# Vision tower on one core: pixels in six chunks with own semaphores, and the last join done by TensorE in tiles of 128 tokens

## What was changed

It has several parts. Pixels are loaded in six chunks of two halves, twelve transfers, each chunk with a semaphore of its own; the token weight is issued second. VectorE takes the even chunks and ScalarE the odd ones; the first products that fill TensorE's time use a zeroed tile rather than the identity; the product that places class token and bias follows the first transposes. In attn0 the second fold of the slice logits takes the place of some filling products. In ffn0 the middle group of each tile is shifted by VectorE instead of TensorE, the 1e-5 is added as an immediate, and the order around tiles 0 to 2 changes, with three filling products at one place. After attn1 `h` is transposed on TensorE and put into `total` by ScalarE, so the last join holds it already. The spreads of the gates begin one pair earlier, GpSimd adds 12 shares, and the join works in four tiles of 128 tokens and one of 32, adding the last four shares straight from their buffers. The output is stored in token order from one queue. Cut to its core:

```diff
-    NORM_FILL = (4, 8, 6, 13)
+    NORM_FILL = (4, 8, 6, 6)
...
+        WHOLE = T // 128
+        LONG = WHOLE * 128
+        ADDED = 2 * (PAIRS - 2)
...
+        def on_vector(t, p):
+            return pairs[t] > 1 and p == 1
...
-        DISPATCHED = {3: ((0,), (1,), (2,)), 4: ((3,), (4,), (5,)), 5: ((), (6,), (7,)), 6: ((), (8,), (9,)), 7: ((), (10,), (11,))}
+        DISPATCHED = {j: ((), (2 * j - 4,), (2 * j - 3,)) for j in range(2, PAIRS)}
...
+        def chunk(k):
+            c, ih = divmod(k, PATCH // IH)
+            return xin[:, c, ih * ROWS:(ih + 1) * ROWS]
...
-            sp.dma_start(tokw[:, :], tok_W).then_inc(s["tokw_in"], 16)
-            for c in range(C):
-                sp.dma_start(xin[0:P // 2, c, :], xv[c, 0:B // 2]).then_inc(s[f"x_in{c}"], 16)
-            sp.wait_ge(s["x_in2"], 2 * 16)
+            for k in range(NCH):
+                sp.dma_start(chunk(k)[0:P // 2, :], chunk_from(k, 0)).then_inc(s[f"x_in{k}"], 16)
+                if k == 0:
+                    sp.dma_start(tokw[:, :], tok_W).then_inc(s["tokw_in"], 16)
...
-            ov = out.rearrange("b n d -> (b n) d")
-            sp.dma_start(slot_out(ov, 0), slot_in(0)).then_inc(s["stored"], 16)
-            sp.dma_start(ov[(NT - 1) * R:T, :], xn[0:T - (NT - 1) * R, NT - 1, :]).then_inc(s["stored"], 16)
-            sp.wait_ge(s["stored"], 48)
+            tokens = out.rearrange("b n d -> (b n) d")
+            sp.dma_start(tokens[0:LONG, :].rearrange("(g p) d -> p g d", p=128), xn[:, 0:WHOLE, :]).then_inc(s["stored"], 16)
+            sp.wait_ge(s["e_rest"], 1)
+            sp.dma_start(tokens[LONG:T, :], xn[0:T - LONG, WHOLE, :]).then_inc(s["stored"], 16)
+            sp.wait_ge(s["stored"], 32)
...
-            engine.wait_ge(s[f"x_in{c}"], 2 * 16)
+            engine.wait_ge(s[f"x_in{k}"], 2 * 16)
...
-            act.dma_start(xin[P // 2:P, 0, :], xv[0, B // 2:B]).then_inc(s["x_in0"], 16)
-            act.dma_start(rowbias[0:1, :], cls_tok.rearrange("a b d -> a (b d)")).then_inc(s["small_in"], 16)
-            act.dma_start(rowbias[1:2, :], row(tok_b)).then_inc(s["small_in"], 16)
-            for c in range(1, C):
-                act.dma_start(xin[P // 2:P, c, :], xv[c, B // 2:B]).then_inc(s[f"x_in{c}"], 16)
+            for k in range(NCH):
+                act.dma_start(chunk(k)[P // 2:P, :], chunk_from(k, 1)).then_inc(s[f"x_in{k}"], 16)
+                if k == 1:
+                    act.dma_start(rowbias[0:1, :], cls_tok.rearrange("a b d -> a (b d)")).then_inc(s["small_in"], 16)
+                    act.dma_start(rowbias[1:2, :], row(tok_b)).then_inc(s["small_in"], 16)
...
+            for k in range(1, NCH, 2):
+                reorder(k, act, evac, s["re_odd"])
...
+                    if on_vector(t, p):
+                        act.wait_ge(s["u_less"], shifted(t, p, True))
...
+            act.wait_ge(s["h_turned"], 1)
+            act.wait_ge(s["const"], CONSTS)
+            for c0, b_, n in ((0, 2, 2 * FULL), (FIRST, 3, REST)):
+                evac(blocked(total[0:D, c0:c0 + n * HW]), own(bank[b_][0:D, :], n)).then_inc(s["h_sum"], 1)
...
-                    for i in range(2):
-                        c0 = i * (NT // 2) * R
-                        n = T - c0 if i else NT // 2 * R
-                        evac(dispT[0:D, c0:c0 + n], bank[5][i * D:(i + 1) * D, 0:n]).then_inc(s["d_sb"], 1)
+                    act.wait_ge(s["d_zero"], 3)
...
-                                        EPSC[:, 0:1].unsqueeze(1).to_broadcast([P, n, im]), ALU.add).then_inc(s["n_step"], 1)
+                nc.vector.tensor_scalar(nsum[:, t % 2, 0:n, 0:im], nsum[:, t % 2, 0:n, 0:im], EPS, None, ALU.add).then_inc(s["n_step"], 1)
+                meanwhile()
...
                     nc.vector.tensor_reduce(umax[:, t, p, :].rearrange("p (k q) -> p k q", q=2), both_parities(t), AX_X, ALU.max).then_inc(s["u_max"], 1)
+                    if on_vector(t, p):
+                        dve.wait_ge(s["u_max"], u + 1)
+                        if t >= 2:
+                            dve.wait_ge(s["r_ps"], t - 1)
+                        nc.vector.tensor_tensor(by_parity(fe[:, t % 2, p]), both_parities(t),
+                                                umax[:, t, p, :].bitcast(F32).rearrange("p (k q) -> p k q", q=2).unsqueeze(3).to_broadcast([128, HH, 2, S]),
+                                                ALU.subtract).then_inc(s["u_less"], 1)
...
+            norms(1, lambda: slice_attention_max(0, 0))
...
-            nc.vector.tensor_tensor(xn[:, :, :].rearrange("p (b t) d -> p b t d", b=2), h[:, :, :].rearrange("p (b t) d -> p b t d", b=2),
-                                    banks[:, 0:2, 0:NT // 2 * D].rearrange("p b (t d) -> p b t d", d=D), ALU.add).then_inc(s["e_res"], 1)
-
...
+            def first_clock(n):
+                for _ in range(n):
+                    blank = xc[:, 0:2, :].rearrange("p t d -> p (t d)")
+                    mm_(bank[7][:, 0:128], blank, blank)
...
-            keep_clock(7, 3)
-            pe.wait_ge(s["tokwT_sb"], 1)
...
+                if k == 0:
+                    first_rows()
+                    pe.wait_ge(s["tokwT_sb"], 1)
...
+            def tokens_turned():
+                pe.wait_ge(s["h_upd"], 3)
+                for t in range(NT):
+                    last = tr(bank[2 + t // FULL][0:D, t % FULL * P:(t % FULL + 1) * P], h[:, t, :], P)
+                last.then_inc(s["h_turned"], 1)
...
+                if k == 3:
+                    keep_clock(7, 3)
+                    tokens_turned()
...
-            keep_clock(4, 2)
+            pe.wait_ge(s["ws_ps"], 1)
+            fold_logits(1)
...
+                    elif p >= 1 and on_vector(t, p - 1):
+                        pe.wait_ge(s["u_less"], shifted(t, p - 1, True))
...
+                if 0 <= t < NT and p < pairs[t] and not on_vector(t, p):
...
+                    if i == 3:
+                        keep_clock(4, 3)
+                        attention_shift(1, 0)
+                        slices(2)
+                        logits(1, 1)
+                        r(0)
+                    else:
+                        slices(i - 1)
+                        attention_shift(i - 2, 0)
+                        r(i - 3)
+                        logits(i - 2, 1)
...
-            def sums(v, start, stop):
-                for t in range(NT):
-                    for a in range(2):
-                        c0 = t * R + a * HW
-                        last = mm_(bank[t // (NT // 2)][slot_rows(a), t % (NT // 2) * D:(t % (NT // 2) + 1) * D], v[:, c0:c0 + SL],
-                                   twin[:, :], start and t % (NT // 2) == 0, stop and t % (NT // 2) == NT // 2 - 1)
-                return last
+            def sums(v, first, last, weighted=None):
+                for g in range(WHOLE):
+                    if weighted is not None and g % 2 == 0:
+                        pe.wait_ge(s["e_w"], weighted + g // 2 + 1)
+                    done = mm_(bank[0][:, g * D:(g + 1) * D], v[:, g * 128:(g + 1) * 128], twin[:, :], first and g == 0, last and g == WHOLE - 1)
+                if last:
+                    done.then_inc(s["e_fin"], 1)
+                rest = mm_(bank[1][0:T - LONG, 0:D], v[:, LONG:T], twin[:, :], first, last)
+                if last:
+                    rest.then_inc(s["e_fin"], 1)
...
-            pe.wait_ge(s["e_w"], 2 * PAIRS)
-            sums(shares[:, (2 * PAIRS - 2) % SHARES * HALF:(2 * PAIRS - 2) % SHARES * HALF + TP], False, True).then_inc(s["e_fin"], 1)
+            for d in (ADDED, ADDED + 2):
+                c0 = d % SHARES * HALF
+                sums(shares[:, c0:c0 + T], False, d == ADDED + 2, d)
```

More of the change, by code:

```diff
@@ L93, in vit_tower_kernel @@
         SILUS, HIDS, PRODUCTS, SHARES, RING = 4, 8, 5, 4, 5
+        WHOLE = T // 128
+        LONG = WHOLE * 128
+        ADDED = 2 * (PAIRS - 2)
+        assert WHOLE == 4 and T - LONG == 32 and ADDED % SHARES == 0
         silu, hid, product = (region[:, o * HALF:(o + n) * HALF].rearrange("p (a n) -> p a n", a=n)
@@ L265, in vit_tower_kernel, with shifted @@
         block = ctx.enter_context(nc.Block())
+        def on_vector(t, p):
+            return pairs[t] > 1 and p == 1
+        def shifted(t, p, mine):
+            return sum(1 for v in range(t + 1) for q in range(pairs[v]) if on_vector(v, q) == mine and (v, q) <= (t, p))
         def row(v):
@@ L392, in _ @@
             act.wait_ge(s["tokwT_ps"], 1)
-            evac(tokwT[:, :, :], bank[0][:, 0:NCH * D].rearrange("p (k d) -> p k d", k=NCH)).then_inc(s["tokwT_sb"], 1)
-            for k in range(0, NCH, 2):
-                reorder(k, act, evac, s["re_even"])
+            evac(tokwT[:, :, :], bank[2][:, 0:NCH * D].rearrange("p (k d) -> p k d", k=NCH)).then_inc(s["tokwT_sb"], 1)
+            for k in range(1, NCH, 2):
+                reorder(k, act, evac, s["re_odd"])
                 act.wait_ge(s["pix_ps"], k + 1)
@@ L540, in slice_attention_exp @@
                     u = sum(pairs[0:t]) + p
```

(131 more changed lines are left out.)

72 lines of the change are left out of this document (35 added, 37 removed).

## What the kernel has to compute

```python
# x (32,3,64,64), patches of 16x16 -> 16 tokens + 1 class token per image: 544 tokens of 64
h = concat(cls_tok, einsum('bnk,ek->bne', patchify(x, 16), tok_W) + tok_b)
h = h + attn0(layernorm(h))   # key softmax over tokens, lam = sm^T v, batch norm of lam, query @ lam
h = h + ffn0(layernorm(h))    # 8 heads: slice weights w = softmax((x_mid @ W_slice + b)/temp)
                              #   token = w^T fx_mid / (sum(w) + 1e-5); softmax(q k^T) v over 64 slices
                              #   out = (out_slice spread by w) @ W_out + b_out
h = h + attn1(layernorm(h))   # causal relu attention, divided by row counts
x = layernorm(h)              # mixture of 16 experts, top 2, hidden 128
disp = top-2 weights of softmax(x @ gate_w + gate_b)
out = h + sum_e disp[e] * ((silu(x @ w1[e]) * (x @ w2[e])) @ w3[e])
```

## Where the time went without the edit

| | us |
|---|---|
| median of 3 runs | 181.06 (180.54 to 183.86) |
| the profiled execution | 181.18, its span 179.4 |
| PE busy | 152.6 (85%) |
| DVE busy | 110.5 (62%) |
| ACT busy | 85.8 (48%) |
| POOL busy | 69.0 (38%) |
| granted TensorE clock, mean of the span | 0.959 |
| granted clock from 73 to 80 us | 0.55 |

### One profiled run, no edit

One profiled execution on the slowest core, in us unless ns is written; L12 is line 12 of the kernel. 1 busy time (PEld: TensorE's weight loads), 2 busy tenths in 40 slices (PEclk: granted clock), 3 DMA queues, 4 the chain that ended last, 5 costly groups with the idle time before them and its releaser, 6 DMA issues.

```text
span 179.4 us, 5796 instructions
## 1 busy us (share of the span) xinstructions
PE 152.6 (85%) x2392; PEld 122.8 (68%) x2392; DVE 110.5 (62%) x297; ACT 85.8 (48%) x199; POOL 69.0 (38%) x145
## 2 busy tenths in 40 slices
PE   6699989987978665999898979999898799999840
PEld 5398968876746453886775868888697677778430
DVE  3122557389786869839868694746265984757620
ACT  0423173422557693745776665571424555446400
POOL 7772007404675629354494553120000001544510
PEclk9999999699999999569999999999969999999998
DMA  4931124992000000000000000000000000000001
GB/s 134 242 77 23 21 53 109 216 220 52 5 0 0 0 4 4 4 0 4 4 4 0 4 5 4 4 5 4 0 4 0 0 0 0 5 0 0 0 5 30
DMA packets 9797, 5.58 MB, mean 31 GB/s; under 512 B 5098, under 2 KB 9194, under 8 KB 9772
## 3 DMA queue, kind: packets, MB, share of 16 engines
q1 hardware_dynamic: 9270, 4.37, 12.2%
q10 hardware_dynamic: 502, 0.85, 1.9%
HBM read 5.08 MB, written 0.14 MB: 29 GB/s over the span
## 4 chain that ended last, share of the span: by engine, by line
PE 45%; DVE 25%; ACT 8%; issue 8%; POOL 6%; DMA 2%; ACTq 1%; POOLq 1%; DVEq 0%
PE bank L1188 38%; POOL total L793 6%; PE bank L1195 5%; DVE usum L1038 3%; DVE nsum L1001 2%; DMA rowbias<-in_L_tok_b_dram 2%; DVE umax L1032 2%; PE bank L1192 2%; ACT etx L375 2%; DVE snT L1008 1%; DVE pT L1017 1%; DVE nsum L999 1%; DVE region L1118 1%; ACT sexp L491 1%; ACT fe L544 1%
## 5 line engine op out<-in xcount | busy, mean ns | idle before, releaser
L793 POOL TENSOR_TENSOR total<-total,fe 128x272 f32<-128x272 f32 x14 | 10.7, 766 | 41.7 <-DVE fe L1166 41.7
L1188 PE MATMUL bank<-ident 128*128 128x128 f32 x102 | 17.7, 331 | 2.3 <-POOL ident L662 1.6
L1188 PEld LDWEIGHTS bank<-ident 128*128 128x128 f32 x102 | 15.4, 234 | 4.4 <-issue 2.4
L618 ACT ACTIVATE region<-bank 128x272 f32<-128x272 f32 x32 | 12.6, 405 | 11.7 <-PE bank L1188 10.1
L764 POOL TENSOR_TENSOR etx<-etx,urec 128x272 f32<-128x272 f32 x16 | 10.4, 650 | 17.1 <-DVE urec L1040 17.1
L1118 DVE TENSOR_TENSOR region<-region,bank 128x272 f32<-128x272 f32 x32 | 13.3, 436 | 5.2 <-ACT region L618 3.6
L524 ACT ACTIVATE region<-bank,imgmask 128x512 f32<-128x512 f32 (+1 forms) x17 | 11.6, 686 | 5.4 <-PE bank L1188 5.3
L375 ACT ACTIVATE region<-bank 128x272 f32<-128x272 f32 (+1 forms) x19 | 8.3, 434 | 10.2 <-PE bank L1195 7.8
L1188 PE MATMUL bank<-sn,region 64*64 64x64 f32 x512 | 12.0, 229 | 1.2 <-ACT fe L544 1.1
L1188 PEld LDWEIGHTS bank<-sn,region 64*64 64x64 f32 x512 | 10.0, 139 | 4.4 <-issue 2.8
L1032 DVE TENSOR_REDUCE umax<-bank 128x8 fp32r<-128x512 f32 x16 | 10.7, 669 | 3.5 <-PE bank L1188 3.4
(11 more groups left out here) (258 smaller groups left out, 377.0 us busy)
## 6 DMA issues: line engine op xcount, KB each, us to landing
w<-in_L_ffn_w_dram SPq DMA_DIRECT2D x5, 512.0 KB, 8.1
region<-in_x_dram ACTq DMA_DIRECT2D x3, 256.0 KB, 7.1
region<-in_x_dram SPq DMA_DIRECT2D x3, 256.0 KB, 6.0
region<-in_L_tok_W_dram SPq DMA_DIRECT2D x1, 192.0 KB, 3.4
wfx_a<-in_L_ffn_W_fx_dram SPq DMA_DIRECT2D x1, 128.0 KB
wx_a<-in_L_ffn_W_x_dram SPq DMA_DIRECT2D x1, 128.0 KB
wout<-in_L_ffn_W_out_dram SPq DMA_DIRECT2D x1, 128.0 KB, 2.3
out_dram<-xn SPq DMA_DIRECT2D x1, 63.8 KB
```

What stands on the lines that cost most here:

```text
L618: nc.scalar.activation(silu[:, n % SILUS, :], bank[2 * n % RING][:, 0:HALF], ACT.Silu).then_inc(s["e_silu"], 1)
L793: nc.gpsimd.tensor_tensor(mine, mine, share[:, d % SHARES, :], ALU.add).then_inc(s["e_acc"], 1)
L1188: return nc.tensor.matmul(o, l, r, start=start, stop=stop)
```

## Measured

The edit saved 6.5% of the run time.

The changed kernel takes 168.59 us (168.38 to 168.80, 4 runs), the kernel before 180.8 us (179.16 to 183.86, 4 runs). The ratio is 0.935, with a 95% interval from 0.929 to 0.942.

What follows compares the result with a forecast made beforehand. The prediction took the chain of waits from engine to engine as the bound. Its terms, 2.8 + 0.7 + 2.4 + 2.0 + 0.4 + 1.4 = 9.7 us, led from 181.1 to 171.4; allowing for losses, it forecast 172.3 us, range 168.5 to 177.

Steps and rivals of the forecast that it cites:

- Tokens: Token stage: transposes of chunk 0 and fillers go ahead of the class and bias product; 2.8 us off.
- the start at 8.8 us: Token stage: first token products can begin near 8.8 us instead of 11.63; the rest keeps its 8.7 us.
- attn0: Stage attn0: fewer fillers on the chain of waits give about 0.7 us.
- ffn0's clock: ffn0, 112 products: three fillers and the new order close the idle time before them; 2.4 us, if the clock holds.
- The 1e-5 as an immediate: ffn0: addition of up to 1.08 us should cost about 0.4 as an immediate; perhaps 2 us over six tiles.
- VectorE's extra work: ffn0: moved shift spares TensorE 0.5 us a tile, adds about 0.7 to VectorE, also on the chain; counted as nothing.
- attn1: Before the experts: seven fewer fillers give 0.4 us.
- The end: Last join: three short products and a plain copy remain behind the last share; 1.4 us off.
- The store: Output store at the kernel's end: its 5.7 us stays, no gain counted.

## Review

### Why the prediction was right in its time and wrong in its parts

The kernel before took 180.8 us, the changed one 168.59. The main cause is the clock of TensorE together with the store. The profile before shows the lower granted clock three times behind the token stage, at 32 to 36 us (0.63), 73 to 80 us (0.54) and 130 to 135 us (0.71), and the profile after in none of these places. The stages around them (attn0, ffn0, attn1) are 3.0, 5.0 and 1.2 us shorter; by the estimates below the clock has about 1.6, 2.5 to 2.9 and 0.4 to 1.2 of that. The store ends 3.2 us sooner. With the old store put back alone the kernel took 171.5 us and the tail was 5.9 us again.

**Tokens, 2.8 us forecast, 0.0 found.** The forecast was that the first token products begin at 8.8 us; they begin at 11.64. Two things were missed. The class and bias product stands in TensorE's order behind the transposes of the token weight, which, issued second, is used at 6.42 us instead of 4.20, then behind four fillers and the first transposes; so it began at 9.02 us and not near 7. And it and the products around it ran at half of full speed: the bias product took 1.64 us and a round of token products 1.54, against 0.91 each at full speed. The speed weighs more than the weight's lateness: with only the store altered (48 of 51 rows; two queues) the weight was used at 5.34 and 5.50 us in the profiled executions, and at half speed the token products still began only at 11.62 and 11.78. In two others (attn0's old order; the old store), at full speed, they began at 10.11 and 9.34 us, and the stage ended at 17.42 and 16.66; the forecast had implied 17.5. So the step that failed is the start at 8.8 us; the rest kept its 8.6 us (11.64 to 20.23), and at full speed took 7.3. With five more fillers ahead of the token weight one execution had the stage's end at 17.78 us, and the clock then fell in attn0 instead; the kernel took 168.56 us, no less.

**attn0, 0.7 us forecast, 3.0 found.** It was put down to fewer fillers. That term was too small, and another was missing. With the old order and a mean granted clock of 0.91 or 0.92 the stage takes 20.1 us, with the new order at 0.91 it takes 18.6, and at full clock 17.05. So the order, in which the second fold of the slice logits (1.1 us of products) and some fillers no longer stand ahead of the turning of the key softmax, is worth about 1.5 us, and the clock about 1.6. The page before showed this fall in its line of 40 slices, and the forecast priced one of three such stretches. That the new order is what keeps the clock up is not shown: in three of seven executions with it the clock fell here all the same.

**ffn0's clock, 2.4 us forecast, 2.5 to 2.9 found.** The stretch of 112 products that took 5.54 us at 0.54 now takes 3.1 (from 69.35 to 72.48), as the next rounds do (3.09); the 48 that open it went from 2.78 to 1.59 us. The low clock lasted to 79.9 us before, and two more pieces there took 0.72 and 0.77 us against 0.42 and 0.68 in the next round, another 0.4. With the three fillers ahead of them taken out, the profiled execution shows a granted clock of 0.55 there and loses 2.06 us. This step was right, in that one execution.

**The 1e-5 as an immediate, 2.0 us forecast, next to nothing found.** The addition's median over six tiles went from 0.86 to 0.72 us, and where it stands on the chain of waits it takes 0.86, 0.92, 0.59 and 0.87, where it took 0.88, 0.92, 0.59 and 0.87. A fifth one, of 1.08 us, took 0.30 and is off the chain; with the same immediate it took 0.65 us where the fillers of ffn0 were left out. Its form did not set its length. In all nine profiled executions each of the 54 additions began while a GpSimd instruction ran and ended 0.02 to 0.05 us behind the end of one, while GpSimd's own instructions kept their lengths (1.26 us for one kind in both kernels). So the addition waited for GpSimd, with a tensor operand and with an immediate alike; no run moved the GpSimd work away.

**The rest of ffn0.** Its 5.0 us are 0.5 us up to the products just named, 2.5 in them, 1.1 between them and the second tile's maximum (0.4 of it the clock, the other 0.7 probably the new order) and 0.2 to 0.4 us a tile later on, where the shift of the middle group has left TensorE. That VectorE's extra work costs nothing net was a fair guess: each later tile is shorter (10.88 against 11.22 us), so its sign was on the good side.

**attn1, 0.4 us forecast, 1.2 found.** The fillers of the last layernorm held TensorE until 135.53 us before, while its operand was ready at 134.76; now TensorE waits for the operand. That is 0.8. The other 0.4 is one group of products at full clock (0.91 us for 1.35). The forecast put the gain down to fewer fillers, but the clock may have given all of it: the 26 took 4.11 us at the lower clock, and at the pace of twelve others (1.41 us) they would have ended near 134.6 (131.50 + 26 x 0.118), ahead of the operand. The two were not separated.

**Experts, nothing forecast, 1.0 found.** The weights of the gates are spread from the third pair on, two a pair, where before some pairs had three. That this gives the 1.0 us was not tried.

**The end, 1.4 us forecast, 1.0 us lost.** "Three short products and a plain copy remain behind the last share" was wrong twice. TensorE is still busy with the sum of `total` when the last share comes, and a product over 128 tokens is not as short as one over 64. Before, 48 passes with weights of 64 columns took 1.63 us; now 30 passes with 128 columns take from 160.28 to 164.0. With each product cut in two halves of 64 tokens, 36 loads took 1.60 us in place of 20 in 2.44, and the wait behind the last share fell from 2.65 to 1.60 us. The Trainium skill, in TensorEngine Tiling (Array Packing), section Available Configurations, lists a configuration of two tiles of 128x64. By its section Key Properties such tiles can load weights and multiply in parallel, each on its own partitions. That the halves of one output ran at 0.044 us a load here against 0.122 agrees with two such tiles working at once.

**The store, kept at 5.7 us by the forecast, 2.6 found.** This is the largest missed term. The old transfers took 51 partitions each, and 34 behind; the new ones 128, and 32. Two queues with 128 partitions: 2.6 us. The old slots on two queues with 48 of 51 rows: 2.8 us. The old slots whole: 5.9 us. So neither the queues nor the gaps between slots made the old store slow, but the partition counts. The mean busy share of the 16 DMA engines stayed at 0.24 or less for 4 us in the store before and reached 0.87 with 48 rows. The Trainium skill has a rule for it, in DMA: Bandwidth & Descriptors, section Why a DMA increments its semaphore by 16 and not by 1: the number of DMA engines of a transfer is the largest up to 16 that divides the size of the slowest dimension on both of its sides. By that rule 51 gives 3 engines, 34 gives 2, and 48, 32 and 128 give 16. These runs agree with it; the traces here don't show the single engines.

The forecast sum was 9.7 us and the spans differ by 12.4. The terms that failed (2.8, 2.0 and 1.4 us forecast and not found, and 1.0 us lost) were outweighed by terms that were missed or too small (store 3.2, attn0 2.3 more, experts 1.0, attn1 0.8 more, ffn0 beyond clock and immediate). That the time fell in the range, by 0.1 us, is luck: errors of both signs met.

### What to carry to other kernels

Price every stretch that the profile shows at the lower granted clock, not only the one that a change seems aimed at, and know that a stage freed of it may pass the fall on to the next. To tell what an order is worth, compare executions at the same granted clock: here a gain of 3.0 us was half order and half clock. Before an instruction is given a cheaper form, see what it ends with: here the addition ended with a GpSimd instruction in either form. Look at the partition counts of a small store on the path's end: here 51 rows a transfer cost 3.1 us over 48. Before small products are merged into wider ones, divide the measured time by the passes: two halves of 64 tokens were cheaper than one product over 128.

### What the runs showed of the hardware

- The record of the granted clock misses the start. In the kernel before, the clock reads 1.00 from 0 to 20 us, and yet a round of 22 token products takes 1.54 us there at 11.63 and 0.91 at 15.70; in the changed kernel, with the same durations, it reads 0.54 from 10 to 15 us. Two variants show 1.00 over rounds of 1.54 us as well. The Trainium skill says in TensorE: Matmul & The Clock Gate, section Seeing it yourself, that clock events in traces have been observed to be unreliable; these rows agree.
- The same order of products and waits ran through attn0 at full clock in four executions and not in three. The stage took 17.05 us, or 18.61 and 19.9 with mean granted clocks of 0.91 and 0.83, without a change of its code.
- A small addition on VectorE (128x24, in place, 128x8 for the last tile) took 0.30 to 0.38 us or 0.57 to 1.07 us, as far as the GpSimd instruction beside it still ran: all 54 ended 0.02 to 0.05 us behind the end of one.
